# Moving the next image's first 1x1 convolution from the attention loop to between centring and variance

**Trace summary.** How to read it: one execution, slowest core, us unless ns; L and a number is a source line. 1 busy time by engine, 2 the same in 40 slices (tenths; PEclk the granted TensorE clock), 3 DMA queues, 4 the chain that set the end, 5 groups by cost and what they waited for, 6 DMA issues and landing times. The chain is left out here.

```text
span 5184.8 us, 71572 instructions
## 1 busy us (share of the span) xinstructions
PE 4885.3 (94%) x23730; PEld 2174.8 (42%) x23730; DVE 3657.7 (71%) x4766; ACT 4084.8 (79%) x4972; POOL 2622.7 (51%) x1767
## 2 busy tenths in 40 slices
PE   4998999869999999999999899999999999997799
PEld 2444444424444444444444344444444444443344
DVE  5878888657777777777777677777777777775554
ACT  2666666558888888888888788888888888886565
POOL 0222222236666666666666666666666666664332
PEclk8999999979999999999999999999999999998899
DMA  2111111044444444444444644444444444444331
GB/s 46 46 44 38 38 38 29 20 61 63 75 75 74 74 73 75 75 74 74 74 75 74 96 79 73 75 73 75 75 73 75 73 75 76 73 75 75 93 86 57
DMA packets 2194308, 349.27 MB, mean 67 GB/s; under 512 B 2176288, under 2 KB 2188864, under 8 KB 2188864
## 3 DMA queue, kind: packets, MB, share of 16 engines
q1 hardware_dynamic: 2192448, 329.14, 38.6%
q10 hardware_dynamic: 1792, 19.27, 1.4%
HBM read 50.79 MB, written 40.28 MB: 18 GB/s over the span
## 5 line engine op out<-in xcount | busy, mean ns | idle before, releaser
L1059 POOL TENSOR_TENSOR nu<-x,y 128x870 f32<-128x870 f32 x600 | 1227.2, 2045 | 1317.8 <-ACT y L1015 1283.7
L1123 DVE SCALAR_TENSOR_TENSOR nu<-pr,nu 128x870 f32<-128x870 f32 x600 | 639.9, 1067 | 582.5 <-POOL nu L1059 574.7
L950 PE MATMUL pr<-h,ma 128*64 128x435 f32 x4800 | 1002.2, 533 | 29.8 <-DVE h L850 11.0
L955 PE MATMUL pr<-h,ma 128*64 128x435 f32 x4800 | 996.3, 530 | 0.0
L950 PE MATMUL pu<-nu,mb 128*64 128x392 f32 x4800 | 950.4, 511 | 19.5 <-DVE h L1130 19.3
L955 PE MATMUL pu<-nu,mb 128*64 128x392 f32 x4800 | 948.1, 511 | 0.0
L1130 DVE TENSOR_TENSOR h<-h,pu 128x392 f32<-128x392 f32 x1200 | 618.9, 557 | 406.2 <-PE pu L955 401.1
L1011 ACT ACTIVATE y<-pr,cst 128x870 f32<-128x870 f32 x600 | 588.4, 981 | 336.8 <-PE pr L955 336.7
L1118 DVE SCALAR_TENSOR_TENSOR pr<-pr,y 128x870 f32<-128x870 f32 x600 | 639.9, 1066 | 7.9 <-ACT y L1015 7.9
L1013 ACT ACTIVATE y<-y,cst 128x870 f32<-128x870 f32 x600 | 613.0, 1022 | 19.5
L950 PEld LDWEIGHTS pr<-h,ma 128*64 128x64 f32 x4800 | 363.7, 135 | 553.6 <-issue 483.0
(11 more groups left out here) (163 smaller groups left out, 5087.4 us busy)
## 6 DMA issues: line engine op xcount, KB each, us to landing
h<-h SPq DMA_DIRECT2D x1152, 217.5 KB, 4.8
xb_scratch<-xp SPq DMA_DIRECT2D x8, 1305.0 KB, 6.1
x<-xb_scratch SPq DMA_DIRECT2D x64, 163.1 KB, 7.8
ha_scratch<-hs SPq DMA_DIRECT2D x64, 157.5 KB, 3.4
ha<-ha_scratch SPq DMA_DIRECT2D x8, 1260.0 KB, 12.4
xin<-in_x ACTq DMA_DIRECT2D x8, 1176.0 KB, 7.5
x<-in_x SPq DMA_DIRECT2D x8, 1176.0 KB, 7.3
x_scratch<-x SPq DMA_DIRECT2D x8, 1176.0 KB, 5.6
```

Of the source, the lines that this page charges most:

```text
L950: nc.tensor.matmul(banks[half, i], middle(i)[:, half], moving(i, 0), start=True, stop=True, skip_group_check=True)
L955: ins = nc.tensor.matmul(banks[half, i], sides(i)[:, half], moving(i, 2 * s - 1), start=False, stop=True, skip_group_check=True)
L1059: P.tensor_tensor(nu[:, (b * PAIRS + k) % NUB, :, 0, :], x[:, b, pair(k)], y[:, (b * PAIRS + k) % 2], ALU.mult).then_inc(nu0_ready, 1)
L1123: V.scalar_tensor_tensor(out=v, in0=p, scalar=2.0, in1=v, op0=ALU.subtract, op1=ALU.mult, reverse0=True).then_inc(nu_ready, 1)
```

**Starting point.**

| | before |
|---|---|
| median of 3 runs | 5186.21 us (5185.95 to 5186.33) |
| profiled execution: its time / span | 5186.61 / 5184.8 us |
| busy: TensorE, VectorE, ScalarE, GpSimd | 94%, 71%, 79%, 51% |
| busy from 390 to 520 us, of 130 us (about one image of mix) | TensorE 115.72, VectorE 104.97, ScalarE 85.72, GpSimd 33.94 us |
| granted TensorE clock in that stretch | 0.92 |

**Reference program.**

```python
h = _bn(x, bn1_w, bn1_b, bn1_m, bn1_v)
h = _c1(h, cw1, cb1)                       # first 1x1 convolution
h = depthwise_3x3(h, dw) + db              # nine taps
h = _c1(_bn(h, bn2...), cw2, cb2)
x1 = h + x
q, k, v = split(_c1(x1, qkv_w), 3)
qp, kp = phi(q), phi(k)                    # per head
out = (qp @ (kp^T v)) / (qp . sum(kp) + EPS)
x2 = x1 + _c1(out, proj_w, proj_b)
xn = layernorm over channels(x2)
x3 = x2 + mlp_w2(gelu(mlp_w1(xn)))
```

**Patch.** The seven matmuls of the next image's first 1x1 convolution (h1) leave the attention loop of TensorE and come after the seven centring matmuls, ahead of the variance matmuls. ScalarE reads their banks after its seven centring copies, and issues the load of the image after next after the variance chain. VectorE's first depthwise tap (TENSOR_SCALAR over the whole image) goes behind the seven normalizations, next to the second tap. The order of the aps ring follows: all num, then all h1.

```diff
-        A_ORDER = [(name, c) for c in range(NCH) for name in ("num", "h1")] + \
+        A_ORDER = [(name, c) for name in ("num", "h1") for c in range(NCH)] + \
...
                         mm(rv, "den", kvm[:, 1, :], chunk(qa, c))
                         mm(ra, "num", kvm[:, 0, :], chunk(qa, c))
-                        if front:
-                            if c == 0:
-                                pe.wait_ge(xin_loaded, 16 * b + 32)
-                            mm(ra, "h1", Wt["cw1"][:], chunk(xin, c))
...
                         mm(rv, "ctr", Wt["center"][:], chunk(x2, c))
+                    if front:
+                        pe.wait_ge(xin_loaded, 16 * b + 32)
+                        for c in range(NCH):
+                            mm(ra, "h1", Wt["cw1"][:], chunk(xin, c))
                     for c in range(NCH):
                         variance(rv, "var", c, NCH * 2 * b)
...
                     for c in range(NCH):
                         guess("den", c, front, "eps", NCH * b + c + 1, den_log, den_inv)
+                    for c in range(NCH):
+                        act.wait_ge(full["ctr"], NCH * b + c + 1)
+                        nact(chunk(xc, c), bank(front, "ctr", c)[0:C, 0:N], ACT.Copy).then_inc(xc_ready, 1)
+                    for c in range(NCH):
                         if front:
                             first_conv(b + 1, c, front)
+                    for c in range(NCH):
+                        deviation("var", b, 0, c, front)
                     if more:
                         load(b + 2)
-                    for c in range(NCH):
-                        act.wait_ge(full["ctr"], NCH * b + c + 1)
-                        nact(chunk(xc, c), bank(front, "ctr", c)[0:C, 0:N], ACT.Copy).then_inc(xc_ready, 1)
-                    for c in range(NCH):
-                        deviation("var", b, 0, c, front)
...
+                    for c in range(NCH):
+                        norm("var", b, 0, c, front)
                     if front:
                         dw_tap(b + 1, 0)
-                    for c in range(NCH):
-                        norm("var", b, 0, c, front)
-                    if front:
                         dw_tap(b + 1, 1)
```

More of the change, by code:

```diff
@@ L614, in body @@
                         guess("den", c, front, "eps", NCH * b + c + 1, den_log, den_inv)
-                        if front:
-                            first_conv(b + 1, c, front)
-                    if more:
-                        load(b + 2)
                     for c in range(NCH):
@@ L622, in body @@
                     for c in range(NCH):
+                        if front:
+                            first_conv(b + 1, c, front)
+                    for c in range(NCH):
                         deviation("var", b, 0, c, front)
+                    if more:
+                        load(b + 2)
                     for u in range(KH * NCH):
@@ L743, in body @@
                         plus(x2, "prj", b, c, front, "projb", x1).then_inc(x2_ready, 1)
-                    if front:
-                        dw_tap(b + 1, 0)
                     for c in range(NCH):
@@ L749, in body @@
                     if front:
+                        dw_tap(b + 1, 0)
                         dw_tap(b + 1, 1)
```

**Effect.** Slower: a run takes 0.87% more time than it did.

The changed kernel takes 5229.96 us (5228.18 to 5230.64, 4 runs) against 5186.08 us of the kernel before on the same chip: 43.9 us more, ratio 1.0087, 95% interval 1.0072 to 1.0102. The profiled execution took 5230.58 us, span 5228.8 us.

A forecast was written before the change was run, and what follows sets the result against it. TensorE was taken to bound the stage before the variance, VectorE the MLP. 2.6 + 1.84 = 4.4 us an image, seven times 31 us, plus 1 us an image for the clock, on 5186 us gave 5223 us, range 5208 to 5240.

The forecast's parts named there:

- the likeliest case: Whole kernel: 5223 us, range 5208 to 5240; slower at 91%, same at 5%, faster at 4%.
- Attention ends earlier: Attention loop: with two matmuls a chunk VectorE sets the pace, 1.84 us a chunk, and attention ends 2.4 us earlier.
- 18 matmuls of 0.75 us: TensorE after attention: 4 projections, 7 centrings and 7 convolutions precede the first variance, making it 2.6 us later.
- The clock, 1 us an image: First projections: TensorE waits for VectorE between them and its clock may fall; 1 us an image added.
- The first tap, 1.84 us an image on VectorE's path: Tap leaves VectorE's idle time before the normalization for the head of its taps; VectorE limits the MLP; 1.84 us.
- Its rival, that the convolutions would find TensorE idle: Between attention and MLP: convolutions fill idle TensorE, 2.4 us earlier attention end kept, tap hidden: 5169 us; faster 4%.

**Why the time rose, and why by more than the likeliest case.**

The kernel became 43.9 us slower, 5229.96 against 5186.08 us; the prediction said 5223 us, slower, and for the main reason that the runs show. **The main cause is the place of the seven convolutions.** Behind the centring they stand in series between the last attention chunk and the first variance matmul. In the attention loop they were covered in part, since VectorE paced that loop at 1.84 us a chunk once they were gone: of their 5.26 us, 3.4 us an image come out as delay even at full clock. With the first tap put back, so that only the convolutions were moved, the kernel took 5224.0 us, 40 us over the kernel before (5183.6 us, measured beside it). With the moved convolutions cut from 448 to 56 columns it took 5198.5 us, 31 us less than the changed kernel.

Times within an image are counted from the start of VectorE's operation that makes the attention weights, as means of the second to the seventh image.

- **Attention ends earlier (said: 12.8 us after VectorE's first operation on it).** Held: 385.61 + 0.62 - 373.26 = 12.97 us in the trace after; attention ends 1.7 us earlier in the image (19.42 against 21.10).
- **18 matmuls of 0.75 us then stand ahead of the first variance, 2.6 us an image later.** The mechanism held, the size was too small. With the clock kept up, by computing the first three projections twice, the first variance came 13.67 us after the end of attention, which is 18 x 0.76. But the delay against the kernel before is 3.4 us (33.11 against 29.72). The prediction took it from one image, in which the kernel before had its first variance at 30.31 us, the latest of the seven that have a front.
- **The clock, 1 us an image.** Under-sized. In the third image TensorE waits 0.85 us for VectorE ahead of the second, third and fourth projection, and over the last four the granted clock averages 0.64, between the levels of 1.2 and 2.4 GHz. Computing the first three projections twice, only to fill these gaps, kept it at 1.00, brought the first variance 2.44 us earlier and the kernel to 5217.8 us. The Trainium skill, TensorE: Matmul & The Clock Gate, Part 1, puts it so that the throttled state is the default and activity lifts it; the trace agrees, with added work that saved 12 us.
- **The first tap, 1.84 us an image on VectorE's path.** In the changed kernel VectorE is the limit in the MLP as said, and its taps follow one another without a wait. Yet the term did not add up as forecast. The normalization got quicker: from the first variance to the second tap the kernel took 16.34 us after, 15.53 before, so of the tap's 1.88 us only 0.81 show. Putting the tap back gave some 6 us, not 13. In its profiled execution the second tap came 2.1 us earlier an image; 0.6 us of that went in the MLP, where VectorE then waited for TensorE, and 1.1 us behind it, where the granted clock was lower in four of six images (0.92, against 0.95 to 0.97 in the changed kernel). The tap moved alone, with the convolutions left in the loop, cost 15 us, about half of it behind the MLP.
- **What was not in the sum.** The rest of the image behind the MLP is 0.45 us shorter after the change (47.48 against 47.93). In the traces of all the kernels run here it goes with the clock granted there: images at 0.97 to 0.98 took 46.8 us for it, those at 0.94 48.3 to 48.5 us, those at 0.92 49.1.

Per image the trace gives 5.83 us to the first variance (3.39 queue, 2.44 clock), 0.81 to the second tap, nothing in the MLP and -0.45 behind it: 6.2 us for six images, 5.4 for the first, 42.6 us together of the 44.0 between the profiled executions (5230.58 - 5186.61). The prediction had 4.4 + 1 = 5.4 us an image. That it lies so near is in part luck: queue and clock were together 2.2 us too small, the tap 1.0 us too large, and the 0.45 us behind the MLP were not in it. Its rival, that the convolutions would find TensorE idle, fell: their 5.26 us in the trace are followed at once by the variance.

What decides where the stretches of low clock fall is not settled. With both the gaps filled and the tap back the kernel still took 5220.2 us: the low stretch that in the changed kernel is spread over the variance and the head of the MLP (0.80 in both, third image) then lay on the head of the MLP alone (0.99, then 0.69), and VectorE waited 1.68 us an image there for TensorE.

**What to carry to other kernels.**

Work of another image that looks like a burden in a loop may be what fills it: before it is moved, count what stands in the engine's queue between the last result of the loop and the next step that others wait for. Here taking it out also left TensorE waiting in gaps of 0.85 us, and the matmuls right behind them paid 2.44 us an image at a lower clock: look whether a move opens such gaps. Where two engines' chains through a stage end close together, mending one returns only the distance to the other.

**What was not expected of the hardware.**

With the convolutions left in the attention loop and cut from 448 to 56 columns, TensorE was busy for all of 23.18 us (busy share 100% in the profile) and its granted clock stayed at 0.50 throughout; with 448 columns in the same place it was at 0.99 from 6.6 us after the start of the loop. Cutting work made the kernel 42 us slower. What in the shorter matmuls kept the clock down, no run here shows.

GpSimd's first square took twice its time beside VectorE's first tap. The kernel before, one line of GpSimd (durations min/median/max), and then the same line with the tap moved away alone:

```profile
L660 POOL TENSOR_TENSOR hid<-xc x14: 925/929/1862, 307.9 to 388.6; 96x448 f32<-96x448 f32 x14
```

```profile
L660 POOL TENSOR_TENSOR hid<-xc x14: 928/930/932, 312.0 to 391.6; 96x448 f32<-96x448 f32 x14
```

In the kernel before the tap runs from 381.58 to 383.42 and the squares begin at 382.35. With the tap out of their way all take 930 ns, which is part of what the normalization gained: GpSimd's first step of it began 2.52 us after ScalarE's first variance in the kernel before (389.52 against 387.00), and 1.60 us after it with the tap moved alone (392.46 against 390.86). The Trainium skill, SBUF — State Buffer, Who interferes with whom, says that a VectorE tensor_scalar which uses both ports can hold the pair it shares with GpSimd for the whole instruction; 1862 ns against 930 agrees with such a block, though no run here tells it from another cause.
